# Cross-attention, self-attention and a feed-forward layer: the activations laid out in SBUF as one run per block, part and piece

## The diff under test

In SBUF, z was laid out by tile, then part, then piece: the 448 tokens that one matmul reads lay as four runs of 112, and 2 x 8 x 112 numbers lay between the starts of two runs. It is now laid out by block, part, piece and tile, so that the same 448 tokens are one contiguous run. The layout of `zT` in DRAM stays. The loads are cut to fit: each of the 16 transfers of the first load becomes eight (one for each of four tiles and two parts), and each of the two of the reload becomes four (one for each tile). A run written in SBUF is now 112 numbers (448 bytes) in both loads; in the first load it was 2 x 112 numbers (896 bytes), and in the reload tiles were copied whole. The semaphore counts follow.

```diff
--- before.py
+++ after.py
@@ -766,8 +766,10 @@
                     load_v(0, 0)
                     load_w(1)
                 for c in range(0, DC, 2):
-                    sp.dma_start(zz[i // 2][:, i % 2 * BT:(i % 2 + 1) * BT, :, c:c + 2].bitcast(F32),
-                                 dram["zT"][:, i * BT:(i + 1) * BT, :, c:c + 2]).then_inc(zz_in[i][c // 2], 16)
+                    for t in range(BT):
+                        for o in range(2):
+                            sp.dma_start(zz[i // 2][:, i % 2, o, c:c + 2, t].bitcast(F32),
+                                         dram["zT"][:, i * BT + t, o, c:c + 2]).then_inc(zz_in[i][c // 2], 16)
             load_v(1, 1)
             with sp.Fori(2, HP - 1, 2) as pair:
                 load_w(pair)
@@ -789,9 +791,9 @@
                         wait(pe, qk_lo, pair * (LOW * NB) + (LOW * (blk - 1) + 2 * (i + 1)))
                     for c in range(half * DC // 2, (half + 1) * DC // 2):
                         if isinstance(pair, int) and pair == 0 and i == 0 and c % 2 == 0:
-                            wait(pe, zz_in[blk][c // 2], 16)
+                            wait(pe, zz_in[blk][c // 2], 32 * BT)
                         for n, (a, b) in enumerate(PASSES):
-                            last = nc.tensor.matmul(ps_p[i][:, 0:BW], w[:, ppar, i, a, c, :], zz[blk // 2][:, blk % 2 * BT:(blk % 2 + 1) * BT, b, c, :],
+                            last = nc.tensor.matmul(ps_p[i][:, 0:BW], w[:, ppar, i, a, c, :], zz[blk // 2][:, blk % 2, b, c].rearrange("p t n -> p (t n)"),
                                                     start=(c == 0 and n == 0), stop=(c == DC - 1 and n == 2))
                     if half:
                         last.then_inc(proj_done, 1)
@@ -1012,8 +1014,9 @@
                 if half:
                     sp.wait_ge(up_done, NF * BLK)
                     for i in range(BLK):
-                        sp.dma_start(zh[:, i * BT:(i + 1) * BT].bitcast(F32),
-                                     dram["zT"][:, (BLK + i) * BT:(BLK + i + 1) * BT]).then_inc(zh_in[i], 16)
+                        for t in range(BT):
+                            sp.dma_start(zh[:, i, :, :, t].rearrange("p o c n -> p (o c) n").bitcast(F32),
+                                         dram["zT"][:, (BLK + i) * BT + t].rearrange("p o c n -> p (o c) n")).then_inc(zh_in[i], 16)
                 load(half * NF + 1, 1, 1)
                 if half:
                     sp.wait_ge(added, NF // 2 * ADDS)
@@ -1058,8 +1061,8 @@
                 wait(pe, gu_lo, n * 2 + (2 * HP + 2))
                 for b in range(BLK):
                     if k == 0 and half:
-                        wait(pe, zh_in[b], 16)
-                    z = lambda part, c: zh[:, b * BT:(b + 1) * BT, part, c, :]
+                        wait(pe, zh_in[b], 16 * BT)
+                    z = lambda part, c: zh[:, b, part, c].rearrange("p t n -> p (t n)")
                     wait(pe, silu_ready, n * BLK + (b - 1))
                     for c in range(DC):
                         for i, (u, v) in enumerate(PASSES):
@@ -1200,8 +1203,8 @@
             cross(nc, dram, keep, first, weights)
         weights.parts = sb("w", [P, 2, 2, 2, DC, P], F32R)
         keep["uT"] = sb("uT", [3 * R, T], F32R)
-        z_first = sb("z_first", [P, NT // 2, 2, DC, TS], F32R)
-        with nc.sbuf_tensor("z_last", [P, NT // 2, 2, DC, TS], F32R) as z_last:
+        z_first = sb("z_first", [P, NB // 2, 2, DC, BT, TS], F32R)
+        with nc.sbuf_tensor("z_last", [P, NB // 2, 2, DC, BT, TS], F32R) as z_last:
             self_attention(nc, dram, keep, weights, (z_first, z_last))
         ffn(nc, dram, keep, weights, z_first)
```

## What the kernel has to compute

```python
def _layernorm(x, axis=-1, eps=1e-05):
    m = jnp.mean(x, axis=axis, keepdims=True)
    v = jnp.var(x, axis=axis, keepdims=True)
    return (x - m) / jnp.sqrt(v + eps)

def _L0_xattn_ref(hidden_states, memory_tokens, memory_mask):
    scores = jnp.einsum('bsd,bmd->bsm', hidden_states, memory_tokens) * scale
    scores = jnp.where(memory_mask[:, None, :], scores, neg_inf)
    attn = jax.nn.softmax(scores, axis=-1)
    readout = jnp.einsum('bsm,bmd->bsd', attn, memory_tokens)
    ...

def _L0_ffn_ref(hidden_states, ln1_w, ln2_w, Wq, Wk, Wv, Wo, A, B, W_in_base, W_up_base, W_down):
    ...
    residual = hidden_states
    x = _rmsnorm(hidden_states, ln1_w)
    attn = _attention(x, Wq, Wk, Wv, Wo)
    mod = MOD_SCALE * jnp.tanh(attn @ A)
    h = _rmsnorm(residual, ln2_w)
    gate_pre = h @ W_in_base.T + mod * (h @ A) @ B
    gate = jax.nn.silu(gate_pre)
    up = h @ W_up_base.T
    mlp_out = gate * up @ W_down.T
    return residual + mlp_out

x = x + _L0_xattn_ref(_layernorm(x, axis=-1), ctx_2048, mask_BxS2_bk0)
x = x + _L0_ffn_ref(_layernorm(x, axis=-1), ...)
return x
```

## Baseline

| | us |
|---|---|
| median of three runs | 3004.2 |
| lowest and highest | 3000.42, 3004.97 |
| the profiled execution's span | 3005.1 |
| TensorE busy in it | 2905.2 (97%) |
| VectorE busy | 1358.4 (45%) |
| ScalarE busy | 855.9 (28%) |
| matmuls from z in feed-forward (L1066 and L1075, 3072 each), busy | 647.9 and 659.0 |
| matmuls from z in the projections (L794, 1536), busy | 337.8 |
| down matmuls (L1090, 2688), busy | 617.6 |

### Its profile

The page is one execution under the profiler, slowest core; times in us unless marked ns, Lnnn a source line. Parts: engine busy times, 40 slices in busy tenths (PEclk is TensorE's granted clock), DMA queues, the critical chain, the costliest instruction groups (busy, mean ns, idle before and its releaser), DMA issues.

```text
span 3005.1 us, 39507 instructions
## 1 busy us (share of the span) xinstructions
PE 2905.2 (97%) x14104; PEld 2474.8 (82%) x14104; DVE 1358.4 (45%) x2644; ACT 855.9 (28%) x1615; POOL 322.9 (11%) x216
## 2 busy tenths in 40 slices
PE   6888987999999999999999999999999999999999
PEld 4777875888888788888888888888888888888887
DVE  4766763666666633333333333333333333333333
ACT  3555552555555521111111111112111111111110
POOL 0001001000000021111111111102111111111110
PEclk8999998999999899999999999999999999999999
DMA  7667667200000031111111111134111111111111
GB/s 244 210 207 217 224 206 222 82 21 21 21 21 22 1 142 43 57 64 50 43 56 63 51 43 56 56 123 173 57 51 56 50 52 55 56 50 44 58 61 56
DMA packets 86368, 254.18 MB, mean 85 GB/s; under 512 B 9200, under 2 KB 29600, under 8 KB 85888
## 3 DMA queue, kind: packets, MB, share of 16 engines
q1 hardware_dynamic: 80640, 227.31, 23.1%
q0 software_dynamic: 5632, 25.69, 2.4%
HBM read 219.15 MB, written 33.82 MB: 84 GB/s over the span
## 4 chain that ended last, share of the span: by engine, by line
PE 65%; issue 0%; DVE 0%
PE ps_u L1075 22%; PE ps_g L1066 21%; PE ps_d L1090 20%; PE ps_g L1054 2%; PE ps_d L1046 0%; DVE out_acc L1154 0%
## 5 line engine op out<-in xcount | busy, mean ns | idle before, releaser
L1075 PE MATMUL ps_u<-z_first,w 128*128 128x448 f32 x3072 | 659.0, 370 | 0.0
L1066 PE MATMUL ps_g<-z_first,w 128*128 128x448 f32 x3072 | 647.9, 366 | 1.5 <-PEq L674 1.5
L1075 PEld LDWEIGHTS ps_u<-z_first,w 128*128 128x128 f32 x3072 | 566.7, 188 | 72.2 <-issue 27.8
L1090 PE MATMUL ps_d<-wd,hid 128*128 128x512 f32 x2688 | 617.6, 390 | 4.0 <-issue 4.0
L1066 PEld LDWEIGHTS ps_g<-z_first,w 128*128 128x128 f32 x3072 | 578.5, 188 | 51.6 <-issue 1.8
L1090 PEld LDWEIGHTS ps_d<-wd,hid 128*128 128x128 f32 x2688 | 505.5, 188 | 109.7 <-issue 4.7
L657 POOL TENSOR_TENSOR w_raw<-w_raw,ln 128x1024 f32<-128x1024 f32 x146 | 276.8, 1902 | 2169.4 <-DMA w_raw<-in_w_in 1798.5
L1141 DVE TENSOR_TENSOR prod<-gate,ps_u 128x448 f32<-128x448 f32 x128 | 79.5, 621 | 920.7 <-PE ps_u L1075 918.7
L1154 DVE TENSOR_TENSOR out_acc<-ps_d,out_acc 128x512 f32<-128x512 f32 x448 | 309.6, 691 | 271.3 <-PE ps_d L1090 271.3
L1112 ACT ACTIVATE gate<-ps_g 128x448 f32<-128x448 f32 x128 | 69.8, 545 | 962.3 <-PE ps_g L1054 962.3
L1117 ACT ACTIVATE hid<-prod 128x448 fp32r<-128x448 f32 x128 | 74.0, 578 | 597.7 <-DVE prod L1141 597.7
(11 more groups left out here) (131 smaller groups left out, 2573.5 us busy)
## 6 DMA issues: line engine op xcount, KB each, us to landing
w_raw<-in_w_in SPq DMA_DIRECT2D x65, 512.0 KB, 3.3
w_raw<-in_w_up SPq DMA_DIRECT2D x65, 512.0 KB, 4.4
wd_raw<-in_w_down SPq DMA_DIRECT2D x65, 512.0 KB, 3.2
ctT_raw<-in_ctxT SPq DMA_DIRECT2D x64, 375.0 KB, 10.2
ctx_raw<-in_ctx SPq DMA_DIRECT2D x48, 500.0 KB
zT_dram<-zT POOLq DMA_DIRECT2D x16, 896.0 KB, 5.5
xa<-in_x SPq DMA_DIRECT2D x16, 448.0 KB, 14.6
xb<-in_x SPq DMA_DIRECT2D x16, 448.0 KB, 11.8
```

The lines of the kernel that those rows point to most:

```text
L1066: nc.tensor.matmul(ps_g[b][:, 0:BW], gu[:, k % 2, 0, u, c, :], z(v, c), start=(c == 0 and i == 0), stop=False)
L1075: last = nc.tensor.matmul(ps_u[b][:, 0:BW], gu[:, k % 2, 1, u, c, :], z(v, c), start=(c == 0 and i == 0), stop=(c == DC - 1 and i == 2))
L1090: last = nc.tensor.matmul(ps_d[(k // 2 * ADDS + at) % 4][:], hid[:, k + g, u, j * P:(j + 1) * P], wd[:, k + g, v, h * 512:(h + 1) * 512], ...
```

## Expected

The prediction took TensorE's matmul start-to-start time as the bound in the projection and feed-forward stages; -21 us for jumps and +4 us for the first load gave -17 us, so 2987 us, range 2960 to 3015.

## Timing with the edit

New time over old: 1.0033, so close to no change.

The kernel with the change took 3014.0 us (median of 8 runs, 3008.9 to 3019.5) against 3004.15 us before (8 runs): a ratio of 1.0033, with a 95% interval of 1.0023 to 1.0043. It is about 10 us slower. The profiled execution has a span of 3012.0 us.

What follows compares the result with a forecast made beforehand.

Steps and rivals of the forecast that it cites:

- TensorE is the bound, and what counts is the time from one matmul to the next: Projection and feed-forward stages: TensorE busy 97% of the span, the chain of waits ending on its matmuls; start-to-start time counts.
- Three jumps cost 2.8 ns a matmul, 21 us in all: Feed-forward and projection matmuls: removing the operand's three jumps between four runs saves 2.8 ns on each of 7680, 21 us.
- The projections' part of the gain: Projection stage: its 1536 matmuls, counted among the 7680, were each to save 2.8 ns.
- A block lands in 13 to 15 us and only the first is waited for longer, by 4 us: First load: 448-byte packets at 25 to 30 ns; TensorE uses a block in about 17 us; cost about 4 us.
- The reload at half time has slack: Reload at half time: slack behind its first block, so no cost for it entered the sum.
- The strongest way to the other side: Loads: slow packets or 128 issues holding the queue; four blocks 86 us, reload 35; costs 25 + 10; 3018 us; slower 0.20.

## Looking back

### Why the prediction was wrong

The kernel became 10 us slower because the first load of the activations is cut into 128 transfers of 112 KB, and SyncE's queue issues one only each 0.51 us; the load then moves about 222 GB/s instead of 339, the first projections wait for it, and TensorE works at half its clock between the waits. That costs 13.4 us; the feed-forward stage, with the contiguous operand, gives back 5.3. In the kernel before with nothing changed but the number of transfers of that load (128 in place of 16, runs of 896 bytes as before) the time rose by 10.5 us; in the change with 64 transfers of 224 KB in place of 128 it was that of the kernel before again (ratio 0.9994, 0.9985 to 1.0003).

The sum was -21 us for the jumps of the operand and +4 us for the load, 2987 us in all. Both terms failed in size, and the second in its mechanism: they came out as about -5 and +13. That 3014.0 us still lies inside the stated range of 2960 to 3015 is luck, since the forecast was of a faster kernel.

- **TensorE is the bound, and what counts is the time from one matmul to the next: right.** When the kernel before read the feed-forward operand in 16 runs in place of 4, 5.2 ns more on each of 6144 matmuls made it 31 us slower.
- **Three jumps cost 2.8 ns a matmul, 21 us in all: one of the two steps that failed.** I compared 448 columns in four runs with 512 and 376 contiguous ones, and what each needs over its columns (16.1 ns against 13.8 and 14.4) differs by 2.3 and 1.7 ns; the 2.8 of the sum is above both, without a reason. With 2 ns the term would have been 15 us, still three times too much. With the operand contiguous and loads like those of before, the matmul of 448 columns still needs about 16 ns over its columns; a block took 10.32 us in place of 10.36, and the feed-forward stage 5.3 us less, at most 0.86 ns a matmul. With 384 columns in place of 448 the overhead was 15 ns. The yardsticks were other matmuls, with other groups and other operands, and most of their 2 ns had nothing to do with runs. What sets them apart isn't known from these runs. That the weight loads of 188 ns set the pace was tried: with 64 columns less a matmul followed each 175 ns, 28 ns sooner (164 us / 5888), so they do not.
- **The projections' part of the gain, 1536 matmuls, 4.3 us of the 21: did not come.** From the first projection of one head pair to that of the next the kernel before takes 67.99 us (557.51 to 625.50) and the kernel after 68.04 (573.37 to 641.41).
- **A block lands in 13 to 15 us and only the first is waited for longer, by 4 us: wrong, the second step that failed.** I priced the packets and not the issues. Packets of 448 bytes came close to what I took: with 64 transfers the load moved 306 GB/s, 23 ns a packet on each of 16 engines. But 32 issues for a block at 0.515 us are 16.5 us. The last quarter of the first block came at 506.6 us, TensorE was through with that block at 514.2, and it had to wait for both later quarters of the second (1.42 and 3.80 us). The waits inside the first block grew from 0.3 and 1.1 us to three of 1.4. The short runs have a smaller part: the load stretch took 82.2 us with 128 transfers of long runs, and 84.1 to 86.5 in three kernels with 128 of short ones.
- **The clock was not in the sum.** Its granted level was 0.51 of full speed from 486 to 510 us and 0.74 from 510 to 530, against 0.77 and 1.00 before, and it was back at full from 540 us on, 15 us after the last wait for z. The first landing came 1.3 us later and the later waits grew by 8.1 us (1.4 to 9.5). The kernel before also waits 2.0 us for VectorE in this stretch, and the kernel after does not, so that of the 13.4 us some 6 go to the work itself; as far as the timeline tells, to work done at 1.2 GHz (six matmuls in 2.6 us where they took 1.5, twelve in 4.54 us where they took 2.70). No kernel had the waits without the low clock, so this share is read from the trace and not shown by a run. The Trainium skill, TensorE: Matmul & The Clock Gate, section "HAM oscillation — how this bites in real kernels", describes a kernel in which the wait for a DMA after each short burst of matmuls slows the clock, so that the next burst starts at the lower level. The trace agrees that such bursts run slow, with six matmuls in 2.58 to 2.61 us between waits of 1.43 and 1.44 us, and 12 in 2.60 us later.
- **The reload at half time has slack: right.** It has the same short runs in 8 transfers of 896 KB and moved 289 GB/s from 2018 to 2036 us, where the kernel before, which copies whole tiles, moved 394 from 2008 to 2027; TensorE's idle time there is 2.03 us after 2.02.
- **The strongest way to the other side named the cause, that 128 issues hold the queue back, and overpriced it.** It took 86 us for the four blocks and a loss of 25 us there, and 10 us more at the reload, which gave 3018. The 128 issues took 71 us (488.3 to 559.1), the work between the arrivals covered more of that, and the reload cost nothing; that 3018 lies near 3014 is errors in both its terms and in the gain of 21. I gave "slower" a chance of 0.20, though the trace of the kernel before held the price: single issues take 0.38 to 0.44 us in it, so 128 of them need 49 to 56 us at least, against the 43 us (485.8 to 528.8) in which the 16 transfers were taken.

The Trainium skill, DMA: Bandwidth & Descriptors, section "Issuing engines are not separate DMA queues", says that the time the sequencer takes to initiate a DMA is usually small beside the DMA itself. Here it is not: 112 KB take 0.34 us at 339 GB/s and 0.48 to 0.52 us to issue. The Trainium skill, DMA: Bandwidth & Descriptors, section "Rules for kernel authors", asks for transfers of 1 MiB or more for the highest rate. The runs agree up to 224 KB and not beyond: with short runs 112 KB each moved 222 GB/s, 224 KB 306 and 896 KB (the reload) 289; with runs of 896 bytes 112 KB moved 242, 448 KB 330 and 896 KB 339.

### What to carry to other kernels

Price a split load by its issues as well as by its packets: bytes of one transfer over the time of one issue (here 0.48 to 0.52 us on one queue) is a ceiling on the rate. Make each transfer so large that its data take longer to move than its issue takes. The price of an access pattern is not to be read from a comparison of different matmuls; change the pattern of one matmul alone, as reading the same columns in 16 runs did here. Where TensorE waits in short turns for a load, the stretch costs more than its waits, because the clock is low in it.

### What the runs showed of the hardware

A jump in TensorE's moving operand, from one run of 4-byte numbers to another far away, cost at most 0.29 ns each for three (four runs of 112; 5.3 us on 6144 matmuls) and 0.43 ns each for the twelve after them (16 runs of 28), about one cycle of 2.4 GHz. Matmuls of 384 columns followed each other each 175 ns although each of their weight loads took 188 ns. SyncE's queue issued transfers of 112 KB each 0.476 us with runs of 896 bytes and each 0.515 us with runs of 448. Packets of 448 bytes moved 306 GB/s and those of 896 bytes 339 in the same stretch at full DMA engines, so halving a run cost about a tenth there and not half; in the reload the short packets moved 338 GB/s in one stretch and 254 in another, and why isn't known. The Trainium skill, DMA: Bandwidth & Descriptors, section "Specifications", puts the least transfer for full rate at 512 bytes. The trace agrees that there is a loss below it, of a tenth in the first load and, against whole tiles, of a quarter in the reload (289 after 394 GB/s).
